# First layer of the 128-row expert tiles with the rows stationary and the weights moving in 512 columns, the hidden values turned by transposes; three buffers for the rows

**Profile.** How to read it: one execution, slowest core, us unless ns; L and a number is a source line. 1 busy time by engine, 2 the same in 40 slices (tenths; PEclk the granted TensorE clock), 3 DMA queues, 4 the chain that set the end, 5 groups by cost and what they waited for, 6 DMA issues and landing times.

```text
span 547.1 us, 9692 instructions
## 1 busy us (share of the span) xinstructions
PE 485.5 (89%) x3314; PEld 370.0 (68%) x3314; DVE 395.0 (72%) x704; ACT 329.1 (60%) x503; POOL 185.6 (34%) x193
## 2 busy tenths in 40 slices
PE   4789999999999998885059999999999999999993
PEld 3343454445454454353058999999999999999993
DVE  3753958798889878676657677876877778777861
ACT  1546666566756554341067687776767777687760
POOL 6950242445443535134401322322132232322311
PEclk9889999999999999586559999999999999999998
DMA  6732011030301011111296677667757775676400
GB/s 172 228 115 77 20 42 55 27 111 21 115 36 51 19 60 39 40 39 48 96 338 224 220 277 234 224 207 251 254 189 230 255 252 193 209 271 232 139 21 19
DMA packets 56330, 77.25 MB, mean 141 GB/s; under 512 B 9162, under 2 KB 47179, under 8 KB 56288
## 3 DMA queue, kind: packets, MB, share of 16 engines
q1 hardware_dynamic: 52272, 65.51, 37.0%
q0 software_dynamic: 4016, 11.20, 5.8%
HBM read 65.50 MB, written 11.77 MB: 141 GB/s over the span
## 4 chain that ended last, share of the span: by engine, by line
PE 42%; DMA 2%; DVE 2%; ACT 2%; issue 1%; SPq 1%; POOL 0%; POOLq 0%
PE O L1426 19%; PE S L1413 15%; PE T L1413 8%; DMA g<-bins 2%; DVE h_l L1351 1%; PE X L1399 1%; ACT h_h L1311 1%; ACT h_f L1307 1%; DVE w_l L1333 0%; POOL out L1276 0%; DVE xe L1346 0%; SPq L1250 0%; SPq L297 0%; SPq L298 0%; DVE o L1365 0%
## 5 line engine op out<-in xcount | busy, mean ns | idle before, releaser
L1276 POOL DMA_INDIRECT out<-o,o_idx x39 | 65.1, 1670 | 208.9 <-DVE o L1365 166.3
L1426 PE MATMUL O<-w_h,h_h 128*128 128x256 f32 x312 | 91.7, 294 | 1.0 <-DVE h_l L1351 0.5
L1426 PE MATMUL O<-w_h,h_l 128*128 128x256 f32 x312 | 88.2, 283 | 0.0
L1426 PE MATMUL O<-w_l,h_h 128*128 128x256 f32 x312 | 88.1, 283 | 0.0
L1413 PE MATMUL S<-xeT_h,w_h 128*128 128x256 f32 (+1 forms) x240 | 67.8, 283 | 2.1 <-DVE xeT_l L1356 2.1
L1413 PE MATMUL S<-xeT_l,w_h 128*128 128x256 f32 (+1 forms) x240 | 68.1, 284 | 0.0
L1413 PE MATMUL S<-xeT_h,w_l 128*128 128x256 f32 (+1 forms) x240 | 68.0, 283 | 0.0
L1351 DVE TENSOR_TENSOR h_l<-h_f,h_h 128x512 fp32r<-128x512 f32 x78 | 51.9, 688 | 20.9 <-ACT h_h L1311 20.9
L1338 DVE TENSOR_TENSOR w_l<-w_raw,w_h 128x2048 fp32r<-128x2048 f32 x23 | 52.7, 2289 | 14.2 <-ACT w_h L1298 14.2
L1426 PEld LDWEIGHTS O<-w_h,h_h 128*128 128x128 f32 x312 | 59.5, 191 | 3.4 <-DVE h_l L1351 2.7
L1426 PEld LDWEIGHTS O<-w_l,h_h 128*128 128x128 f32 x312 | 59.7, 191 | 0.0
(11 more groups left out here) (184 smaller groups left out, 1112.6 us busy)
## 6 DMA issues: line engine op xcount, KB each, us to landing
w_raw<-W SPq DMA_DIRECT2D x46, 1024.0 KB, 6.7
g<-bins SPq DMA_DIRECT2D x16, 260.0 KB, 3.0
xt<-x SPq DMA_DIRECT2D x8, 512.0 KB, 4.6
pay<-x SPq DMA_DIRECT2D x8, 512.0 KB, 3.5
bins<-padding POOLq DMA_DIRECT2D x2, 1170.0 KB, 7.7
mi<-mask SPq DMA_DIRECT2D x8, 128.0 KB, 4.5
miT<-maskT SPq DMA_DIRECT2D x8, 128.0 KB, 2.7
g<-bins SPq DMA_DIRECT2D x7, 130.0 KB, 2.1
```

The costliest lines, as they stand in the source:

```text
L1276: pool.indirect_dma_start(out=out_rows, out_offset=bass.IndirectOffsetOnAxis(ap=o_idx[b.h][:, t:t + 1], axis=0), in_=o_sb[b.h][:, t, :], i ...
L1426: mm = pe.matmul(O[t][:, 0:H], hh[b.h][:, f, z], ww[b.h][:, f, :], start=(f == 0 and n == 0), stop=(f == FC - 1 and n == 2))
```

**Old kernel.**

| what | before |
|---|---|
| median of 3 runs | 550.32 us (544.03 to 550.5) |
| profiled execution, its time | 548.83 us |
| its span in the profile | 547.1 us |
| TensorE matmul busy | 485.5 us (89%) |
| TensorE weight load busy | 370.0 us (68%) |
| VectorE busy | 395.0 us (72%) |
| ScalarE busy | 329.1 us (60%) |
| GpSimd busy | 185.6 us (34%) |
| mean granted TensorE clock | 0.936 |
| DMA queue of the loads, share of 16 engines | 37.0% |

**Task.**

```python
E, H, FFN = 8, 256, 1024
x = x + tanh(g_xattn) * attention(layernorm(x), ctx, mask)      # 16 heads, 64 keys
h = layernorm(x)
route = sigmoid(h @ Wr + br)
max_prob, max_ind = max(route, axis=1), argmax(route, axis=1)
for e in range(E):
    mask = (max_ind == e)[:, None]
    y = gelu(h @ W1[e]) @ W2[e]           # (n,256) @ (256,1024), (n,1024) @ (1024,256)
    out = out + mask * y
x = x + tanh(g_ffn) * out * max_prob
```

**Modification.** In tiles of 128 rows the first layer takes the turned rows as the stationary operand and moves W1 in 512 columns, so that a bank holds 128 rows by 512 hidden values, in 12 matmuls for the tile (before: 48 of 128 columns). The GELU then works on that; eight transposes turn its result into the other two banks, from which ScalarE takes the high part and VectorE the low part. In such a step TensorE's order is another: the turn of the rows stands within the first half of b's second layer, the first layer follows it, and the second half of b's second layer (output rows 128 to 255) comes last, with the transposes between its parts. On VectorE the first of the two low hidden parts of such a tile moves behind the normalization of the next tile. The step after begins with the turn of its rows. The rows of a tile have three buffers where they had two. The diff, without the list of semaphore names:

```diff
--- before.py
+++ after.py
@@ -33,6 +33,7 @@
+NG = 3
...
@@ -79,6 +80,7 @@
         self.n = tile_halves(k)
         self.v0 = sum(tile_halves(i) for i in range(k))
         self.u0 = 2 * self.v0
+        self.singles = sum(tile_halves(i) == 1 for i in range(k))
         self.s0 = sum(tile_halves(i) for i in range(k % 2, k, 2))
         self.nu, self.w = 2 * self.n, HT * self.n
         self.v_before = self.v0 - (tile_halves(k - 1) if k else 0)
@@ -1195,7 +1197,7 @@
         A.close()
 
 
-        g_sb = [sb(f"g{i}", [P, 2, ROW], f32) for i in range(2)]
+        g_sb = [sb(f"g{i}", [P, 2, ROW], f32) for i in range(NG)]
         xe = sb("xe", [P, 2, H], f32)
         gelu_0 = sb("gelu_0", [P, 1], f32)
         xeT_h = sb("xeT_h", [P, HC, TT], f32r)
@@ -1227,11 +1229,16 @@
         def unit_of(z, a, u):
             return z[a.h][:, unit(a, u).start:unit(a, u).stop, 0:a.w]
 
+        def turned_hidden(u):
+
+            return HB[2 + u][:].rearrange("p (f n) -> p f n", n=HT)
+
         def turned(a):
             return X[0][:].rearrange("p (c n) -> p c n", c=HC)[:, :, 0:a.w]
 
         HB = [bank[n] for n in ("S0", "S1", "T0", "T1")]
-        (w1_in, w2_in), (g_in, osc) = w_in, ([s[f"{n}{i}"] for i in range(2)] for n in ("g_in", "osc"))
+        (w1_in, w2_in), osc = w_in, [s[f"osc{i}"] for i in range(2)]
+        g_in = [s[f"g_in{i}"] for i in range(NG)]
 
         with nc.Block() as blk:
 
@@ -1246,10 +1253,10 @@
                     load_weights(sp, 1, a)
 
                 def load_rows(a):
-                    wait(sp, s["o_ready"], a.v_before)
+                    wait(sp, s["o_ready"], Tile(a.k - NG + 1).v0 if a.k >= NG else 0)
                     r = sp.value_load(tab[0:1, 0, a.k:a.k + 1], min_val=0, max_val=BINS - a.w)
-                    sp.dma_start(g_sb[a.h][:, 0:a.n], bins[bass.ds(r, a.w), :].rearrange("(n p) c -> p n c", p=P))\
-                      .then_inc(g_in[a.h], 16)
+                    sp.dma_start(g_sb[a.k % NG][:, 0:a.n], bins[bass.ds(r, a.w), :].rearrange("(n p) c -> p n c", p=P))\
+                      .then_inc(g_in[a.k % NG], 16)
 
                 tiles = [Tile(k) for k in range(NT)]
                 load_rows(tiles[0])
@@ -1307,8 +1314,13 @@
                     act.activation(h_f[u][:], HB[u][:], ACT.Gelu).then_inc(s["gelu_done"], 1)
                     if u == 0:
                         wait(act, s["y_done"], a.v_before)
-                    act.wait_ge(s["gelu_done"], a.u0 + u + 1)
-                    act.copy(unit_of(h_h, a, u), h_f[u][:].rearrange("p (f n) -> p f n", n=a.w)).then_inc(s["h_hi"], 1)
+                    if a.n == 2:
+                        act.wait_ge(s["gelu_done"], a.u0 + u + 1)
+                        act.copy(unit_of(h_h, a, u), h_f[u][:].rearrange("p (f n) -> p f n", n=a.w)).then_inc(s["h_hi"], 1)
+
+                def hidden_high(a, u):
+                    act.wait_ge(s["hT_done"], 2 * a.singles + u + 1)
+                    act.copy(unit_of(h_h, a, u), turned_hidden(u)).then_inc(s["h_hi"], 1)
 
                 def step(w, a, b):
                     if a is None and w is not None:
@@ -1322,6 +1334,9 @@
                     if a is not None:
                         for u in range(a.nu):
                             hidden(a, u)
+                        if a.n == 1:
+                            for u in range(a.nu):
+                                hidden_high(a, u)
 
                 run_tiles(step)
 
@@ -1339,17 +1354,18 @@
                        .then_inc(s["w2_ready"], 1)
 
                 def normalize(a):
-                    dve.wait_ge(g_in[a.h], 16 * (a.m + 1))
+                    dve.wait_ge(g_in[a.k % NG], 16 * (a.k // NG + 1))
                     wait(dve, s["xeT_done"], a.k)
-                    g = g_sb[a.h]
+                    g = g_sb[a.k % NG]
                     for t in range(a.n):
                         dve.tensor_scalar(xe[:, t, :], g[:, t, 0:H], g[:, t, C_MEAN:C_MEAN + 1],
                                           g[:, t, C_RSTD:C_RSTD + 1], ALU.subtract, ALU.mult).then_inc(s["xe_ready"], 1)
 
                 def hidden_low(a, u):
                     dve.wait_ge(s["h_hi"], a.u0 + u + 1)
-                    dve.tensor_tensor(unit_of(h_l, a, u), h_f[u][:].rearrange("p (f n) -> p f n", n=a.w),
-                                      unit_of(h_h, a, u).bitcast(f32), ALU.subtract).then_inc(s["h_ready"], 1)
+                    z = turned_hidden(u) if a.n == 1 else h_f[u][:].rearrange("p (f n) -> p f n", n=a.w)
+                    dve.tensor_tensor(unit_of(h_l, a, u), z, unit_of(h_h, a, u).bitcast(f32), ALU.subtract)\
+                       .then_inc(s["h_ready"], 1)
 
                 def rows_low(a):
                     dve.wait_ge(s["xeT_hi"], a.k + 1)
@@ -1357,7 +1373,7 @@
                        .then_inc(s["xeT_ready"], 1)
 
                 def output(b, t):
-                    g = g_sb[b.h]
+                    g = g_sb[b.k % NG]
                     if t == 0:
                         wait(dve, osc[b.h], 16 * b.s0)
                         dve.tensor_copy(o_idx[b.h][:, 0:b.n], g[:, 0:b.n, C_ID])
@@ -1379,11 +1395,13 @@
                         normalize(w)
                     if w is not None:
                         w1_low(w)
-                    if a is not None:
+                    if a is not None and a.n == 2:
                         for u in range(a.nu - 1):
                             hidden_low(a, u)
                     if w is not None and not first:
                         normalize(w)
+                    if a is not None and a.n == 1:
+                        hidden_low(a, 0)
                     if a is not None:
                         hidden_low(a, a.nu - 1)
 
@@ -1404,6 +1422,8 @@
                         pe.wait_ge(s["xeT_ready"], a.k + 1)
                         pe.wait_ge(s["w1_ready"], w1_count(a))
                     wait(pe, s["gelu_done"], a.bank_free(u))
+                    if a.k and tile_halves(a.k - 1) == 1 and u >= 2:
+                        pe.wait_ge(s["h_ready"], Tile(a.k - 1).u0 + u - 1)
                     for f in unit(a, u):
                         z = slice(f * P, (f + 1) * P)
                         o = (f - unit(a, u).start) * a.w
@@ -1412,6 +1432,25 @@
                         for n, (l, r) in enumerate(terms):
                             mm = pe.matmul(HB[u][:, o:o + a.w], l, r, start=(n == 0), stop=(n == len(terms) - 1))
                     mm.then_inc(s["l1_done"], 1)
+
+                def first_layer_rows(a, u):
+
+                    if u == 0:
+                        pe.wait_ge(s["xeT_ready"], a.k + 1)
+                        pe.wait_ge(s["w1_ready"], w1_count(a))
+                    wait(pe, s["gelu_done"], a.bank_free(u))
+                    z = slice(u * F // 2, (u + 1) * F // 2)
+                    terms = [(xx[:, c, 0:HT], w[:, c, z]) for c in range(HC) for w, xx in
+                             ((w1_h[a.h], xeT_h), (w1_l[a.h], xeT_h), (w1_h[a.h], xeT_l))]
+                    for n, (l, r) in enumerate(terms):
+                        mm = pe.matmul(HB[u][:], l, r, start=(n == 0), stop=(n == len(terms) - 1))
+                    mm.then_inc(s["l1_done"], 1)
+
+                def turn_hidden(a, u):
+                    pe.wait_ge(s["gelu_done"], max(a.u0 + u + 1, a.bank_free(2 + u)))
+                    for f in range(FC // 2):
+                        mm = pe.transpose(turned_hidden(u)[:, f, :], h_f[u][:, f * P:(f + 1) * P], identf[:])
+                    mm.then_inc(s["hT_done"], 1)
 
                 def second_layer(b, t, chunks):
                     if t == 0 and chunks[0] == 0:
@@ -1428,9 +1467,24 @@
                     if chunks[-1] == FC - 1:
                         mm.then_inc(s["y_done"], 1)
 
+                def step_single(a, b):
+                    second_layer(b, 0, range(0, FC - 3))
+                    turn(a)
+                    second_layer(b, 0, range(FC - 3, FC))
+                    for u in range(2):
+                        first_layer_rows(a, u)
+                    second_layer(b, 1, range(0, 4))
+                    turn_hidden(a, 0)
+                    second_layer(b, 1, range(4, 6))
+                    turn_hidden(a, 1)
+                    second_layer(b, 1, range(6, FC))
+
                 def step(w, a, b):
-                    lead = 0 if b is None else FC - 2 if b.n == 2 else 2
-                    if b is not None:
+                    if a is not None and a.n == 1:
+                        step_single(a, b)
+                        return
+                    lead = 0 if b is None or b.n == 1 else FC - 2
+                    if lead:
                         second_layer(b, 0, range(0, lead))
                     if a is not None:
                         turn(a)
```

(4 more changed lines are left out.)

**Forecast.** TensorE was taken to bound the stage of the experts; per period 1.7 us saved against 3.9 us lost to waiting on VectorE, net 2.2 us, 7 x 2.2 = 15 us slower, to 565 us, range 554 to 575.

**After the run.** The edit cost 4.2% of the run time.

The change made the kernel slower: 570.99 us (570.75 to 572.64, 4 runs) against 549.46 us, a ratio of 1.0419 with a 95% interval of 1.0346 to 1.0492. The forecast was 565 us, range 554 to 575.

A forecast was written before the change was run, and what follows sets the result against it.

The forecast's parts named there:

- What bounds the stage: Stage of the experts: TensorE bounds it, busy for 32.75 of a 32.9 us period of three tiles, seven times over.
- What is saved: First layer of a 128-row tile on TensorE: 3.8 us for 5.33, plus a 0.2 us gap gone, together 1.7 us.
- What the new order costs: End of a 128-row tile's step: TensorE waits 4.4 us for VectorE's chain behind the late output, 3.9 us lost.
- The clock: TensorE's new gaps: a clock falling there from 1.00 would cost more; no size given.
- the 15 us forecast: Whole kernel: net loss of 2.2 us in each of seven periods, 15 us, leading to 565 us.
- The strongest way to the other side: Late output ready early enough, or low weights overlapping more: only 7 x 1.7 us saved, 538 us; faster by over 2%: 0.07.
- The third row buffer: Row loads: a third buffer shortens little, as TensorE hardly waited for anything; no size given.

**Why the prediction was right, and what it left out of the sum.**

The main cause, shown: in each of the seven steps with a 128-row tile, TensorE's last work is now the second half of the wide tile's second layer, and VectorE's fixed order holds 2.28 us of low weights, the next rows' normalization and the low hidden halves behind the output of that half. TensorE idles for 3.2 us before the next turn, and the granted clock falls to 0.50 at the end of the gap or within 2 us behind it. With that one output moved behind the next tile's work on VectorE, and nothing else changed, the kernel took 538.34 us instead of 570.99, 1.5% under the kernel before the change.

- What bounds the stage. The forecast said that TensorE does, with a period of 32.9 us for three tiles. Right for the old order. With the output moved, periods took 31.50 to 32.70 us; in one of 31.55 TensorE was busy for 31.24. But in the step of a 128-row tile the work of ScalarE and VectorE on the weights is then as long as TensorE's, and TensorE waits 0.3 us at its end.
- What is saved. The forecast was 1.7 us per small tile: 1.5 by twelve matmuls of 512 columns and eight transposes in place of 48 matmuls of 128 columns, and 0.2 by a gap that goes. The first part is right: the twelve took 2.86 us and the transposes 0.88, for 5.33 before, and TensorE's busy time in a period fell by 1.5 us (32.75 to 31.24 with the output moved). The second part was not seen with the output moved: TensorE idled 0.3 us in that period, where it had idled 0.15.
- What the new order costs. The forecast was a gap of 4.4 us from the end of the step to the second layer, 3.9 us without the turn. The mechanism was right and the size slightly high: 383.15 to 387.25 is 4.1 us, 3.7 without the turn. VectorE starts its next instruction about 0.08 us before the end that the records show for the one ahead, so 0.48 and 0.73 us count as 0.40 and 0.65 in the chain.
- The clock. This is the step that the sum lacked. The forecast named a falling clock as something that would cost more and gave it no price and no place in the 565 us. It fell with each gap: 24 matmuls took 4.60 us in one period, and 3.11 where the gap was filled with transposes that do nothing for the result. With the gaps filled the clock stayed at 1.00 and the kernel took 559.79 us, so the clock cost 11.2 us, about half of the loss.
- Why 565 came near 571. Without the clock's part the loss was 10 to 12 us (559.79 against 549.46, and 2.1% by the ratio), or 13 by the period (34.77 us with the gaps filled against 32.90, seven times), where 15 were forecast. The clock's 11 us, which were left out, were partly offset by that. Had the gaps cost the 15 us forecast and the clock its 11, the time would have been 576 us, just above the forecast's upper bound of 575: that the number fits as well as it does is in part luck.
- The strongest way to the other side, 538 us, asked that VectorE's work overlap the step after all. It did not in the change. With the output moved behind that work the kernel took 538.34 us. That this is the forecast's very number is partly chance: beside it the kernel before took 548.2 us, less than the 549.46 beside the changed one, so the gain was 8 us by the ratio of 0.985 and 10 by the medians, not 7 x 1.7 = 12. With only the low weights moved ahead of the output the kernel took 546.11 us, no different from before.
- The third row buffer. The forecast said that it shortens little, as TensorE hardly waited for anything. That is a wait of the old order, and for the new one the step failed: with two buffers the kernel took 581.56 us, over 10 us more, since the next rows can then load only when the late output has been made. The third buffer in the old order was not tried alone; VectorE waited there for loads of rows in four places, 2.8 us in all.

The page "TensorE: Matmul & The Clock Gate" of the Trainium skill, section "HAM oscillation — how this bites in real kernels", describes a loop whose waits put TensorE back on the half clock, so that each new burst of matmuls starts slowly and the price is paid in each pass instead of once. This trace agrees in the main: clock 1.00 before the gap, then about 3 us or more at 0.50, in one pass after another, and 11.2 us in all. In three of the seven passes, though, TensorE began again at the full clock and lost it 1.5 to 2 us later.

**What to carry to other kernels.**

When one engine's order changes, read the other engines' order against it: a result that is now ready late must also be taken late, or all that stands behind its reader waits with it. Look for the sign in the trace, an engine that idles before a small instruction (here 3.16 us before an output of 0.48) and a long one right behind it that needed nothing of it. Then price a gap on TensorE at more than its length: here a gap of 3.2 us cost another 0.9 to 2.3 us in slow matmuls, 1.5 in the mean, while gaps of about 1 us cost nothing more (the clock stayed at 1.00).

**What the runs showed of the hardware.**

A matmul in fp32r of 128 columns took 111 ns from start to start at the full clock (48 in 5.33 us), one of 256 columns 120 ns (24 in 2.88) and one of 512 columns 240 ns (12 in 2.86 to 2.88). So 128 columns cost nearly as much as 256, and 512 cost twice as much as 256: the same product of a 128-row tile took 5.33 us in 48 matmuls of 128 columns and 2.86 us in 12 of 512. Each matmul has a weight load of its own, and these were busy for 32.45 of 32.90 us in the period before the change, so the runs do not tell whether the columns or the weight loads set the 111 ns.

The clock did not fall in the idle stretch alone but also behind it. In the period from 383.15 us it was still 1.00 when TensorE began again at 386.3, and fell about 1.5 us later, under full work; in the next period it fell before the first transposes and stood at 0.50 until after 428 us, the longest of the seven low stretches (four transposes took 1.08 us there instead of 0.44, and 24 matmuls 5.28 us). Two whole periods of the changed kernel, in the columns of the windows (us, busy time of PE, PEld, DVE, ACT and POOL, granted clock, DMA share, GB/s):

```profile
347.44:383.15 35.71, 32.52 (x246) 31.50 (x246) 25.45 (x32) 24.28 (x29) 8.30 (x5) 0.95 0.64 215
...
419.41:456.51 37.10, 33.91 (x246) 32.85 (x246) 25.45 (x32) 24.27 (x29) 8.75 (x5) 0.91 0.61 205
```

With the gap filled a period took 34.77 us. The same gap of 3.2 us so cost 0.9 us by the clock in the period from 347.44 (35.71 us), 1.5 in the one from 383.15 (36.26) and 2.3 in the one from 419.41 (37.10).
